# Attention with a piecewise score function: output matmuls two batches behind the scores, and the square of e + 0.04 in place of one fused operation

**Profile.** How to read it: one execution, slowest core, us unless ns; L and a number is a source line. 1 busy time by engine, 2 the same in 40 slices (tenths; PEclk the granted TensorE clock), 3 DMA queues, 4 the chain that set the end, 5 groups by cost and what they waited for, 6 DMA issues and landing times.

```text
span 1156.1 us, 24025 instructions; the slowest of 8 cores (1146.7 to 1156.1 us)
## 1 busy us (share of the span) xinstructions
PE 967.8 (84%) x8267; PEld 503.4 (44%) x8288; DVE 885.9 (77%) x929; ACT 782.2 (68%) x960; POOL 240.5 (21%) x189
## 2 busy tenths in 40 slices
PE   1578998999899999899989989987876587978777
PEld 1466554555455455455445545442222233433333
DVE  5595999899899999999999999998895343333422
ACT  2466788788788788878878878887771344353444
POOL 1002113312403501331240330143000303030300
PEclk9999999899899899999989989996568799999899
DMA  9760200200200020020020000009901000303011
GB/s 223 193 214 13 29 2 1 29 2 1 29 1 2 2 28 2 2 28 2 2 29 2 2 2 1 2 20 177 152 1 55 19 18 19 128 1 128 1 73 73
DMA packets 41556, 49.37 MB, mean 43 GB/s; under 512 B 26336, under 2 KB 31584, under 8 KB 41184
## 3 DMA queue, kind: packets, MB, share of 16 engines
q0 software_dynamic: 31760, 13.63, 10.2%
q1 hardware_dynamic: 9680, 34.20, 8.9%
HBM read 53.07 MB, written 8.39 MB: 53 GB/s over the span
## 4 chain that ended last, share of the span: by engine, by line
PE 62%; DVE 16%; issue 10%; ACT 7%; DMA 3%; POOL 1%; DVEq 0%; ACTq 0%; POOLq 0%
PE ps L284 37%; PE ps L285 22%; DVE pool_e L697 7%; ACT pool_e L547 4%; DMA pool_w<-W_attn 3%; DVE stats L651 2%; PE ps L323 1%; ACT pool_e L549 1%; ACT pool_e L578 1%; PE ps L440 1%; DVE pool_kt L634 1%; POOL msum L604 1%; DVE pool_e L662 1%; PE ps L358 1%; DVE pool_e L690 1%
## 5 line engine op out<-in xcount | busy, mean ns | idle before, releaser
L547 ACT ACTIVATE pool_e<-ps 128x1024 bf16<-128x1024 f32 x544 | 530.2, 1026 | 143.1 <-PE ps L285 120.7
L697 DVE SCALAR_TENSOR_TENSOR pool_e<-pool_e 128x1024 bf16<-128x1024 bf16 x512 | 610.6, 1240 | 17.8 <-ACT pool_e L547 10.2
L284 PE MATMUL ps<-pool_w,pool_l 128*128 128x256 bf16 (+1 forms) x2111 | 281.3, 284 | 20.7 <-DMA pool_w<-W_attn 14.1
L604 POOL TENSOR_TENSOR msum<-msum 128x65 f32<-128x65 f32 x120 | 138.3, 1152 | 589.8 <-DVE msum L639 575.4
L285 PE MATMUL ps<-pool_e,pool_kv 128*64 128x512 bf16 (+3 forms) x1472 | 216.3, 357 | 53.3 <-DVE pool_e L697 42.7
L284 PEld LDWEIGHTS ps<-pool_w,pool_l 128*128 128x128 bf16 x2112 | 197.1, 100 | 99.7 <-issue 68.4
L285 PE MATMUL ps<-pool_q,pool_kt 64*128 64x512 bf16 (+3 forms) x1472 | 191.2, 350 | 18.7 <-ACT pool_e L547 9.0
L284 PE MATMUL ps<-pool_e,pool_l 128*128 128x512 bf16 x501 | 122.6, 390 | 33.5 <-ACT pool_e L578 25.5
L285 PEld LDWEIGHTS ps<-pool_e,pool_kv 128*64 128x64 bf16 x1472 | 75.1, 112 | 164.1 <-issue 159.8
L578 ACT ACTIVATE pool_e<-ps,b_sb 128x512 bf16<-128x512 f32 x128 | 83.8, 687 | 82.7 <-PE ps L284 82.5
L285 PEld LDWEIGHTS ps<-pool_q,pool_kt 64*128 64x128 bf16 x1472 | 58.5, 98 | 125.3 <-issue 121.2
(11 more groups left out here) (58 smaller groups left out, 667.6 us busy)
## 6 DMA issues: line engine op xcount, KB each, us to landing
pool_av<-x_nat SPq DMA_DIRECT2D x16, 1024.0 KB, 5.8
pool_kv<-x_nat SPq DMA_DIRECT2D x16, 512.0 KB, 5.7
pool_w<-W_attn POOLq DMA_DIRECT2D x24, 256.0 KB, 6.8
y<-pool_kt SPq DMA_DIRECT2D x8, 512.0 KB, 3.4
y<-pool_kv SPq DMA_DIRECT2D x8, 512.0 KB, 3.4
pool_l<-W_proj POOLq DMA_DIRECT2D x2, 1024.0 KB, 16.5
pool_l<-V POOLq DMA_DIRECT2D x2, 1024.0 KB, 30.4
pool_l<-U POOLq DMA_DIRECT2D x2, 1024.0 KB, 42.4
```

The costliest lines, as they stand in the source:

```text
L284: return tensor.matmul(o, l, r, skip_group_check=True, start=st, stop=sp)
L547: j = scalar.activation(eb[N % 4], S, AF.Relu)
L604: gpsimd.tensor_add(msum[:, j, :], msum[:, j, :], msum[:, j - 1, :]).then_inc(s_ms, 1)
L697: vector.scalar_tensor_tensor(g, e, G_LIN, e, ALU.add, ALU.mult).then_inc(s_g, 1)
```

**Starting point.**

- time, median of 3 runs: 1156.13 us (1155.68 to 1157.13)
- profiled execution: its own time, and its span (slowest core): 1157.66 us, 1156.1 us
- spans of the 8 cores: 1146.7 to 1156.1 us
- TensorE matmul busy: 967.8 us (84%)
- VectorE busy: 885.9 us (77%)
- ScalarE busy: 782.2 us (68%)
- GpSimd busy: 240.5 us (21%)
- chain that ended last: PE 62%, DVE 16%, issue 10%, ACT 7%, DMA 3%
- mean granted TensorE clock, 8 cores: 0.932 to 0.945

**Task.**

```python
def polymax(x):                        # X_INT = -100, Y_INT = 1, POWER = 2, DIVISOR = 1000
    lin_cond = (x >= X_INT) & (x <= 0)
    lin = jnp.where(lin_cond, -0.01 * x + 1, 0.0)
    poly = jnp.where(x > 0, x ** 2 + 1, 0.0)
    return (poly + lin) / 1000.0
...
# x: [4, 4096, 1024]; 16 heads of 64; U1 [1024, 256], V1 [256, 4096], U2 [4096, 256], V2 [256, 1024]
xl = layernorm(x)
q, k, v = split(xl @ W_attn)           # by heads
att = einsum('bhid,bhjd->bhij', q, k) / 8
att = where(causal, att, -inf)
att = polymax(att)                     # not a softmax: no row sum, no division
x = x + einsum('bhij,bhjd->bhid', att, v) @ W_proj
P = layernorm(x) @ U1
H = gelu(P @ V1 + b1)
x = x + (H @ U2) @ V2 + b2
```

**Patch.** The output matmuls of steps N - 4 and N - 3 now follow the scores of N and N + 1 (before: N - 2 and N - 1), with six g buffers in place of four. For steps off the diagonal the fused operation is split: VectorE first adds 0.04 to e in place, and one step later multiplies the result by itself into g. Since (e + 0.04)^2 = e(e + 0.08) + 0.0016, the constant is taken out of the scale of the sums of v. The adding up of a finished group of 512 queries moves from three to five steps behind.

```diff
@@ -19,7 +19,8 @@
 G_LIN = 0.08
 M_LIN = -0.08
 OUT_SCALE = 1e-3 / 64
-PREF_SCALE = 1e-3
+
+PREF_SCALE = 1e-3 * (1 - 0.0016 / 64)
 
 
 def view(pool, byte_off, dtype, shape):
@@ -148,6 +149,7 @@
         av = view(pool_av, 0, BF16, [128, NP, OWNT])
         eb = [view(pool_e, 2048 * i, BF16, [128, 2, 512]) for i in range(4)]
         gb = [view(pool_e, 8192 + 2048 * i, BF16, [128, 2, 512]) for i in range(4)]
+        gb += [view(pool_w, 2048 * i, BF16, [128, 2, 512]) for i in range(2)]
         nb = view(pool_e, 16384, BF16, [128, 2, 512])
         wkv = [view(pool_w, 12288 + 4096 * b, BF16, [128, DC, 256]) for b in range(2)]
         wq = [view(pool_w, 20480 + 2048 * b, BF16, [128, DC, 128]) for b in range(2)]
@@ -221,6 +223,7 @@
         s_qk = sem("scores_done")
         s_e = sem("scores_free")
         s_dg = sem("diag_step")
+        s_sh = sem("e_shifted")
         s_g = sem("g_ready")
         s_av = sem("av_done")
         s_ave = sem("av_evacuated")
@@ -389,7 +392,7 @@
                 for kt, q0, n, o in s["pieces"]:
                     for h in range(2):
                         j = mm(ps[h * 64:(h + 1) * 64, bk + q0: bk + q0 + n], kv[b][:, kt, 128 + h * 64:192 + h * 64],
-                               gb[N % 4][:, h, o:o + n], s["first"], True, (0, h * 64))
+                               gb[N % 6][:, h, o:o + n], s["first"], True, (0, h * 64))
                     if s["diag"]:
                         for h in range(2):
                             mm(ps[h * 64:(h + 1) * 64, bk + q0: bk + q0 + n],
@@ -403,7 +406,7 @@
                                    qT[b][h * 64:(h + 1) * 64, own * 128:(own + 1) * 128], False, True, (h * 64, h * 64))
                 j.then_inc(s_av, 1)
 
-            for N in range(0, NP * NS + 2, 2):
+            for N in range(0, NP * NS + 4, 2):
                 p, n = divmod(N, NS)
                 if N < NP * NS:
                     if n == 0:
@@ -417,9 +420,9 @@
                         if n == NS - 2:
                             for _ in gen:
                                 pass
-                if N >= 2:
-                    attend(N - 2)
-                    attend(N - 1)
+                if N >= 4:
+                    attend(N - 4)
+                    attend(N - 3)
 
 
             def project_out(j):
@@ -677,14 +680,23 @@
                                             ALU.mult, ALU.add).then_inc(s_ave, 1)
 
             diags = 0
-            for N in range(NP * NS + 3):
+            shifts = 0
+
+            def square(N):
+                vector.wait_ge(s_sh, shifts)
+                if N >= 6:
+                    vector.wait_ge(s_av, N - 5)
+                vector.tensor_mul(gb[N % 6], eb[N % 4], eb[N % 4]).then_inc(s_g, 1)
+
+            for N in range(NP * NS + 5):
                 p, n = divmod(N, NS)
                 if N < NP * NS:
-                    vector.wait_ge(s_e, N + 1)
-                    if N >= 4:
-                        vector.wait_ge(s_av, N - 3)
-                    e, g = eb[N % 4], gb[N % 4]
+                    e, g = eb[N % 4], gb[N % 6]
                     if STEPS[n]["diag"]:
+                        square(N - 1)
+                        vector.wait_ge(s_e, N + 1)
+                        if N >= 6:
+                            vector.wait_ge(s_av, N - 5)
                         mask = tril[:, 0, :].unsqueeze(1).broadcast_to([128, 8, 128])
                         g8 = g.rearrange("p h (i c) -> p (h i) c", c=128)
                         vector.tensor_mul(g, e, e).then_inc(s_dg, 1)
@@ -694,12 +706,18 @@
                         vector.tensor_mul(g8, g8, mask).then_inc(s_g, 1)
                         diags += 1
                     else:
-                        vector.scalar_tensor_tensor(g, e, G_LIN, e, ALU.add, ALU.mult).then_inc(s_g, 1)
+                        vector.wait_ge(s_e, N + 1)
+                        vector.tensor_scalar(e, e, G_LIN / 2, None, ALU.add).then_inc(s_sh, 1)
+                        if N and not STEPS[(N - 1) % NS]["diag"]:
+                            square(N - 1)
+                        shifts += 1
                     if p + 1 < NP and n % 2 == 0:
                         for u in units_of_step(n) + units_of_step(n + 1):
                             evacuate((p + 1) * NU + u)
-                if N >= 3 and STEPS[(N - 3) % NS]["last"]:
-                    finish_group((N - 3) // NS * 4 + STEPS[(N - 3) % NS]["c"])
+                elif N == NP * NS:
+                    square(N - 1)
+                if N >= 5 and STEPS[(N - 5) % NS]["last"]:
+                    finish_group((N - 5) // NS * 4 + STEPS[(N - 5) % NS]["c"])
 
             def moments2(j):
                 vector.wait_ge(s_pr, j + 1)
```

**After the run.** The kernel now needs 3.6% less time.

The kernel took 1115.35 us where it took 1155.91 us before: a ratio of 0.9639, 95% interval 0.9606 to 0.9673.

A forecast was written before the change was run, and what follows sets the result against it. The prediction took VectorE and TensorE as both nearly full in the seven passes and VectorE as the bound in the last; savings of 28 us and 6 us there gave 1156 - 34 = 1122 us, range 1098 to 1143.

The forecast's parts named there:

- The total: Whole kernel: 1156 us less 34 us gives 1122 us, range 1098 to 1143; faster 0.86.
- The seven passes, 28 us of the 34 forecast: Passes that also project the next pair, about 665 us: four fifths of 35 us of TensorE's waits saved, 28 us.
- four fifths of TensorE's waits for VectorE: Seven passes: waits are 5.3% of about 665 us, 35 us, of which 28 us were expected back.
- VectorE's shorter step: Off-diagonal steps: split operation costs VectorE 1.11 us in place of 1.24, 8 us less per pass.
- TensorE itself being the bound after that: Seven passes: once 28 of 35 us of waits are gone, TensorE's own work sets the time.
- The last pass, 6 us forecast: Last pass, VectorE the bound (91.4 of 100 us): its 8 us saving, partly eaten by TensorE, leaves 6 us.
- the 8 us worked out for it: Last pass: VectorE's saving from steps of 1.11 us in place of 1.24.
- A low clock was to eat part of the gain: Last pass: TensorE at a granted clock of 0.68 cuts VectorE's 8 us gain to 6 us.
- The way to the other side: Off-diagonal steps: addition no faster than the product, 693 ns; step 0.14 us longer, about 1200 us; slower 0.10.
- the 420 estimated: Off-diagonal steps: VectorE's in-place addition of a constant takes about 420 ns, an estimate no row shows.

**Why the time was right and the sum was not.**

**The measured cause.** The change took the kernel from 1155.9 to 1115.4 us mainly by the delay of the output matmuls: with the delay alone, the fused operation kept, it took 1128.5 us. VectorE was the fullest engine (628 of 668 us in the seven passes), and the delay cut its time without work from 40.0 to 19.8 us there and from 9.4 to 1.8 us in the last pass, 27.8 us together. Most of what it cut in the seven passes were waits at the diagonal steps for an e that ScalarE finished late (23.2 us before, 10.1 with the delay). The reason for these is read from the program and not shown by a run of its own: before, the scores of the next batch stood behind output matmuls that waited for a g still being made, so TensorE and ScalarE could not get far enough ahead of VectorE. It was not the clock: with matmuls added so that the granted clock stayed at 1.00 at the ends of the seven passes, the waits at the diagonal steps stayed at 21.5 us. The split of the fused operation gave the other 13 us (by the traces 6.3 in the seven passes and 7.4 in the last), and only together with the delay and with each square one step behind its sum: without the delay the kernel took 1307.3 us, and with each square right behind its own sum 1157.8 us.

- *The total* was right: 1122 us forecast in a range of 1098 to 1143, 1115.35 measured. Of the two terms under it, one had the right size for a wrong reason and the other was far too small.
- *The seven passes, 28 us of the 34 forecast,* gave 27.4, cut where VectorE starts the first pass and the last. That the size fits is luck. It was worked out as four fifths of TensorE's waits for VectorE. Those waits did nearly vanish (25.5 to 2.8 us in about the same stretch), but this was the wrong engine to count on: with the delay alone TensorE's waits in these passes went from 50.4 to 54.3 us while the passes shortened by 21 us. The engine that set the pace was VectorE, and its own idle time was the sum to make.
- *VectorE's shorter step in these passes* brought 6.3 us (648.5 to 642.2), though VectorE's busy time fell by 83 us in them. "TensorE itself being the bound after that" missed a third engine: TensorE now came to the first diagonal step of each pass before GpSimd had scaled the running sums, and waited 16.1 us for them in the seven passes and 4.3 in the last. In good part GpSimd had become later: one of its additions per pass took 6.8 us beside VectorE's unbroken sums and squares, and the scaled sums were ready 13.1 us after VectorE's last copy, where it had been 10.7. With the sums scaled in three parts, each as soon as it was complete, the kernel took 1089.9 us with the split and 1125.5 us without it, so the split was worth 35.7 us once that wait was out of its way.
- *The last pass, 6 us forecast,* gave 16.1. This is the term that was most mis-sized. The delay was given nothing there, and gave 8.7 us. The split gave 7.4, near the 8 us worked out for it, but by two errors that nearly cancel: the step was costed by adding durations, 1.11 us against 1.24, while independent operations overlap, and from start to start the fused ones stood 1.14 us apart and a sum with a square 0.94 us, 0.20 x 64 = 13 us in the pass rather than 8; and TensorE's wait of 4.3 us for the scaled sums stood at its start. A low clock was to eat part of the gain, while the mean granted clock rose from 0.64 to 0.89. The clock itself was a small matter: with matmuls added to fill TensorE's idle time in that pass, five of the six cores whose clock rose won 2.5 to 3.7 us; and with them added at the ends of the seven passes, the clock stayed at 1.00 there and the passes took 664.2 in place of 668.3 us.
- *The way to the other side,* a sum no faster than the square at 693 ns, fell: the sum takes 443 ns, near the 420 estimated. The Trainium skill, in "VectorE: DVE Perf Modes", section "The perf-mode tier table", puts an operation of a tensor and a constant in bf16 at twice the rate of one of two tensors. This trace agrees in direction: 443 against 693 ns for 1024 elements a partition. No theory of mine named what really lay on the other side, a ring of scores, relu, sum, square, output matmuls and the next scores: with the split but without the delay a batch took 3.19 us in it, and the kernel was 13% slower.

**What to carry to other kernels.**

When two engines hand work to each other in a ring, don't sum the waits of one of them: find the engine with the least idle time and ask what its idle time waits for; putting the consumer one batch further behind took away 28 of the 49 us of that idle time here, and without it a split that makes the producer's result come later cost 13%. Cost an engine's step by the distance from start to start, and keep dependent operations one step apart. When a faster engine brings little, look at what the others now wait for at the stage's ends before calling the stage bound: here it was a sum on GpSimd, the least busy engine, and taking that wait away gave another 25.5 us. And cut a trace into stages where the engine that sets the pace starts them: GpSimd's scaling, which the change itself moved, put 5 us of the last pass into the seven before it.

**What the hardware showed that was not expected.**

- A wait between two VectorE operations of which the second reads what the first wrote: sum and square of one step started 0.59 us apart, independent ones 0.33, and 1.20 against 0.94 us per step made the kernel 42 us slower. The Trainium skill, in "VectorE: DVE Perf Modes", section "The DRAIN you can't avoid", says that copies with a semaphore after each took as long as with one after the last; this trace agrees as far as that goes, for the operations that started 0.33 us apart each signal a semaphore too; what cost the 0.26 us was that the second one waited for the first.
- GpSimd's pace followed what VectorE did. Its 120 additions were busy 138.3 us before and 105.1 us after, but one in each of the seven passes, at 6.5 to 6.8 us in place of a median of 0.58 us, lasted as long as VectorE's sums and squares came without a gap, and ended within 0.2 us of VectorE's first pause. With VectorE pausing 0.17 us in every step the longest took 0.73 us.
- TensorE's granted clock fell to 1.2 GHz at nearly every end of a pass before (0.50 from 392 to 400 us, right behind 1.33 us in which TensorE stood still between output matmuls); with four added matmuls in each of the last two batches it stayed at 2.4 GHz through all seven passes on the core shown, at little gain.
